# Whole pairs first: listing 128-row pairs of one expert ahead of mixed 64-row halves

### What does this kernel compute?

```python
h = _L0_tok_ref(x, ...)          # batch norm, 3x3 depthwise convolution, 64x64 linear: 4 images of 4096 tokens
h = concatenate([cls_tok, h])    # 4 x 4097 rows of 64
h = h + _L0_attn_ref(_layernorm(h), Wqkv, bqkv)      # linear attention with decay
h = h + _L0_ffn_ref(_layernorm(h), Wr, br, W1, b1, W2, b2)
# _L0_ffn_ref: 64 experts, the two best for each token
logits = xf @ Wr + br
topk_logits, topk_idx = jax.lax.top_k(logits, 2)
gates = jax.nn.softmax(topk_logits, axis=1)
combine = zeros((T, E)).at[arange(T)[:, None], topk_idx].add(gates)
for e in range(64):
    hid = jax.nn.relu(xf @ W1[e] + b1[e])            # 64 -> 128
    y = hid @ W2[e] + b2[e]                          # 128 -> 64
    out = out + combine[:, e:e + 1] * y
```

### Which lines change?

The number of whole pairs of halves is computed for each extent (64 experts and one spare), and the list is laid out with all pairs first and the single halves after them, so it is built over twice as many entries. The row count guarantees that the first three laps of eight units (24 of 40 units) hold pairs only. For them SP issues four loads of 128 rows instead of eight of 64, ACT stages four weight blocks and DVE none, PE makes products over 128 rows, and DVE adds four bias blocks. The last two laps are unrolled with the old half-by-half code. Of the empty rows' fills, POOL does 9 instead of 19, SP 28 instead of 26 and ACT 28 instead of 20, 16 of them after the list's load. The constant matmuls wait for other events at the start of the first phase (32 in place of 26), and 16 stand between the phases, where none was.

```diff
@@ -79,6 +79,9 @@
 STAGED_V = 2
 RING = 8
 LAPS = UNITS // RING
+WHOLE_LAPS = (-(-OUT_ROWS // HALF) - EXT) // UH // RING
+EXT2 = 2 * EXT
+assert LAPS * RING == UNITS
...
+        def arrived_a(n):
+
+            if whole(n):
+                return UB * 16 * (n + 1)
+            return UB * 16 * WHOLE_LAPS + UH * 16 * (n + 1 - WHOLE_LAPS)
+
+        def arrived_b(n):
+            return 16 * (n + 1)
+
+        def whole(n):
+
+            return not isinstance(n, int) or n < WHOLE_LAPS
+
+        def units(eng, *stages, looped=LAPS):
 
 
             def step(n, r):
@@ -399,10 +416,10 @@
                         f(n - 1, r - lag + RING)
             for r in range(RING):
                 step(0, r)
-            with eng.Fori(1, LAPS) as n:
+            with eng.Fori(1, looped) as n:
                 for r in range(RING):
                     step(n, r)
-            for u in range(UNITS, UNITS + max(lag for lag, _ in stages)):
+            for u in range(looped * RING, UNITS + max(lag for lag, _ in stages)):
...
-        PADS_SP, PADS_ACT = 26, 46
+        PADS_SP, PADS_ACT = 28, 56
...
             def load_a(n, r):
-                sp.load(half_regs, tbl_row[0:1, 1, bass.ds(unit(n, r) * UH, UH)])
-                at = [sp.snap(half_regs[k], min_val=0, max_val=EMPTY // HALF) for k in range(UH)]
+                if whole(n):
+                    sp.load(half_regs[0:UB], entries(1, n, r).rearrange("o (k h) -> o k h", h=2)[:, :, 0])
+                else:
+                    sp.load(half_regs, entries(1, n, r))
                 if later(n):
                     sp.wait_ge(a_sent[r], UB * 16 * n)
-                for k in range(UH):
-                    half = slice(k % 2 * HALF, (k % 2 + 1) * HALF)
-                    sp.dma_start(xin[r][half, k // 2, 0:ROW0],
-                                 by_half[bass.ds(at[k], 1)].rearrange("o p c -> p (o c)")).then_inc(a_in[r], 16)
+                if whole(n):
+                    for k in range(UB):
+                        row = sp.snap(half_regs[k], min_val=0, max_val=EMPTY)
+                        sp.dma_start(xin[r][:, k, 0:ROW0], slots[bass.ds(row, P)]).then_inc(a_in[r], 16)
+                else:
+                    for k in range(UH):
+                        half = slice(k % 2 * HALF, (k % 2 + 1) * HALF)
+                        row = sp.snap(half_regs[k], min_val=0, max_val=EMPTY)
+                        sp.dma_start(xin[r][half, k // 2, 0:ROW0], slots[bass.ds(row, HALF)]).then_inc(a_in[r], 16)
             for r in range(RING):
                 load_a(0, r)
             sp.wait_ge(s_dense, 10)
...
-            with sp.Fori(1, LAPS) as n:
+            with sp.Fori(1, WHOLE_LAPS) as n:
+                for r in range(RING):
+                    load_a(n, r)
+            for n in range(WHOLE_LAPS, LAPS):
...
-            keep_busy(12)
-            pe.wait_ge(s_tbl, PADS)
+            keep_busy(18)
+            pe.wait_ge(tbl_in_row, 16)
+            for p in range(HOMES):
+                pe.wait_ge(s_sent[p], GROUPS // HOMES * TILES * 16)
             keep_busy(6)
-            pe.wait_ge(s_tbl, TBL)
-            keep_busy(6)
-            pe.wait_ge(tbl_in_row, 16)
-            keep_busy(2)
-
-            def turn_unit(arrived, per, turned, copied):
+            pe.wait_ge(filled, 16 * (PADS_ACT + 1))
+            pe.wait_ge(filled_pool, 16 * (EXT - PADS_ACT))
+            keep_busy(8)
...
                 def hidden(n, r):
                     u = unit(n, r)
                     pe.wait_ge(copied, u + 1)
-                    pe.wait_ge(staged_v, u + 1)
+                    if staged_v and not (by_whole and whole(n)):
+                        pe.wait_ge(staged_v, u + 1 - (WHOLE_LAPS * RING if by_whole else 0))
                     pe.wait_ge(staged_s, u + 1)
                     if older(n, r):
                         pe.wait_ge(relud, u - 1)
                     bank = (ps_q, ps_k)[r % 2]
-                    for k in range(UH):
-                        m = pe.matmul(bank[:, k * HALF:(k + 1) * HALF], wst[r % 4][0:ONE + 1, k, 0:HID],
-                                      xT[r % 2][0:ONE + 1, k * HALF:(k + 1) * HALF], start=True, stop=True)
+                    span = P if by_whole and whole(n) else HALF
+                    for k in range(W // span):
+                        m = pe.matmul(bank[:, k * span:(k + 1) * span], wst[r % 4][0:ONE + 1, k, 0:HID],
+                                      xT[r % 2][0:ONE + 1, k * span:(k + 1) * span], start=True, stop=True)
                     m.then_inc(hidden_done, 1)
...
+            hidden_a, outs_a = products_unit(True, a_xT, a_wv, a_ws, a_hid, a_hmm, a_y, a_ymm)
+            hidden_b, outs_b = products_unit(False, b_xT, b_wv, b_ws, b_hid, b_hmm, b_y, b_ymm)
+            units(pe, (0, turn_unit(a_in, arrived_a, a_turn, a_xT)), (1, hidden_a), (2, outs_a), looped=WHOLE_LAPS)
+            keep_busy(8)
+            pe.wait_ge(a_y, UNITS)
+            keep_busy(4)
+            for r in range(RING):
+                pe.wait_ge(a_sent[r], LAPS * UB * 16)
+            keep_busy(4)
+            units(pe, (0, turn_unit(b_in, arrived_b, b_turn, b_xT)), (1, hidden_b), (2, outs_b))
...
+            v.tensor_scalar(rounded, halves, 0.5, -0.25, ALU.mult, ALU.add).then_inc(s_tbl, 1)
+            b(PADS + 7)
+            v.tensor_scalar(rounded, rounded, ROUND, None, ALU.add).then_inc(s_tbl, 1)
+            b(PADS + 8)
+            v.tensor_scalar(size[:, 0:EXT], rounded, ROUND, 2.0, ALU.subtract, ALU.mult).then_inc(s_tbl, 1)
+            b(PADS + 9)
+            v.tensor_tensor(size[:, EXT:EXT2], halves, size[:, 0:EXT], ALU.subtract).then_inc(s_tbl, 1)
+            v.tensor_tensor(first[:, EXT:EXT2], first[:, 0:EXT], size[:, 0:EXT], ALU.add).then_inc(s_tbl, 1)
+            b(PADS + 10)
+            v.tensor_tensor_scan(ends, zero[:, 0:1].to_broadcast([P, EXT2]), size, 0.0, ALU.add, ALU.add
                                  ).then_inc(s_tbl, 1)
-            b(PADS + 5)
-            v.tensor_tensor(starts, ends, halves, ALU.subtract).then_inc(s_tbl, 1)
-            b(PADS + 6)
-
-            v.scalar_tensor_tensor(shift, ext_base, 1.0 / HALF, starts, ALU.mult, ALU.subtract).then_inc(s_tbl, 1)
-
-            def by_entry(ap, n=EXT):
+            b(PADS + 12)
+            v.tensor_tensor(starts, ends, size, ALU.subtract).then_inc(s_tbl, 1)
+            b(PADS + 13)
+            v.tensor_tensor(shift, first, starts, ALU.subtract).then_inc(s_tbl, 1)
...
+            def stage_a(n, r):
+
+                if not whole(n):
+                    stage(n, r, 0, a_ymm, a_wv)
+
+            def stage_b(n, r):
+                stage(n, r, 3, b_ymm, b_wv)
+
+            def stage(n, r, table, out_done_, staged):
+                u = unit(n, r)
+                v.load(owners[0:STAGED_V], tbl_row[0:1, table, bass.ds(u * UH, STAGED_V)])
+                if older(n, r, 4):
+                    v.wait_ge(out_done_, u - 3)
+                for k in range(STAGED_V):
+                    e = v.snap(owners[k], min_val=0, max_val=(E - 1) * WCOLS)
+                    m = v.tensor_copy(wst[r % 4][:, k, :], wall[:, bass.ds(e, WCOLS)])
+                m.then_inc(staged, 1)
+
+            def add_b2(n, r, by_whole, table, weight, done):
+                entries = tbl_row[0:1, table, bass.ds(unit(n, r) * UH, UH)]
+                span = P if by_whole and whole(n) else HALF
+                if span == P:
+                    v.load(owners[0:UB], entries.rearrange("o (k h) -> o k h", h=2)[:, :, 0])
+                else:
+                    v.load(owners, entries)
+                for k in range(W // span):
                     e = v.snap(owners[k], min_val=0, max_val=(E - 1) * C)
-                    half = slice(k % 2 * HALF, (k % 2 + 1) * HALF)
-                    acc = xin[r][half, k // 2, ACC:ROW1]
-                    m = v.scalar_tensor_tensor(acc, b2s[half, bass.ds(e, C)], weight(k // 2)[half], acc,
+                    first, block_ = k * span % P, k * span // P
+                    half = slice(first, first + span)
+                    acc = xin[r][half, block_, ACC:ROW1]
+                    m = v.scalar_tensor_tensor(acc, b2s[half, bass.ds(e, C)], weight(block_)[half], acc,
                                                ALU.mult, ALU.add)
                 m.then_inc(done, 1)
...
-            pad_extents(act, PADS_SP + 8, PADS_ACT, filled)
+            pad_extents(act, PADS_SP + 8, PADS_SP + 12, filled)
             act.wait_ge(tbl_out, 16)
             act.dma_start(tbl_row[:, 0:3], tbl_dram[0:3].rearrange("a p k -> a (p k)").unsqueeze(0)
                           ).then_inc(tbl_in_row, 16)
+            pad_extents(act, PADS_SP + 12, PADS_ACT, filled)
...
-            def stages(table, out_done_, staged):
+            def stages(table, by_whole, out_done_, staged):
                 def stage(n, r):
                     u = unit(n, r)
-                    act.load(act_owners, tbl_row[0:1, table, bass.ds(u * UH + STAGED_V, UH - STAGED_V)])
```

(110 more changed lines are left out.)

14 lines of the change are left out of this document (5 added, 9 removed).

### What does the profiler show before the change?

How to read it: one execution, slowest core, us unless ns; L and a number is a source line. 1 busy time by engine, 2 the same in 40 slices (tenths; PEclk the granted TensorE clock), 3 DMA queues, 4 the chain that set the end, 5 groups by cost and what they waited for, 6 DMA issues and landing times.

```text
span 912.7 us, 18963 instructions
## 1 busy us (share of the span) xinstructions
PE 768.3 (84%) x4734; PEld 628.1 (69%) x4734; DVE 662.6 (73%) x2500; ACT 463.3 (51%) x1606; POOL 474.0 (52%) x473
## 2 busy tenths in 40 slices
PE   2799999999999755668788887879729999999992
PEld 1367667666766552267688887768629999999992
DVE  4258999999999968068787887878826676666661
ACT  3466566556655620166566665655415544454440
POOL 0000455445534556506565565656645777777775
PEclk9899999999999976955555555555555555555555
DMA  8299960000000001212222222222031223222210
GB/s 271 76 316 180 168 98 21 15 16 17 21 15 15 18 18 36 53 28 67 52 62 64 58 58 56 58 62 62 27 94 45 70 73 82 69 69 69 73 31 0
DMA packets 89873, 61.22 MB, mean 67 GB/s; under 512 B 40201, under 2 KB 82260, under 8 KB 89540
## 3 DMA queue, kind: packets, MB, share of 16 engines
q1 hardware_dynamic: 72818, 41.91, 21.6%
q0 software_dynamic: 14976, 18.11, 6.7%
q10 hardware_dynamic: 2002, 0.37, 0.2%
HBM read 30.33 MB, written 33.22 MB: 70 GB/s over the span
## 4 chain that ended last, share of the span: by engine, by line
PE 50%; SPq 14%; DVE 11%; issue 10%; POOL 6%; DVEq 3%; DMA 2%; ACT 1%; POOLq 1%; ACTq 0%
SPq L477 11%; PE ps_conv L578 9%; PE ps_q L751 7%; PE ps_k L751 6%; POOL out L544 3%; DVE img L1251 3%; PE ps_o L665 2%; PE ps_tok L737 2%; PE ps_q L640 2%; PE ps_p L763 2%; PE ps_v L763 2%; PE ps_conv L737 2%; PE ps_p L652 2%; SPq L471 2%; PE ps_conv L581 2%
## 5 line engine op out<-in xcount | busy, mean ns | idle before, releaser
L519 POOL DMA_INDIRECT slot_rows<-rows,posi x128 | 143.5, 1121 | 199.5 <-DVE rows L954 163.5
L535 POOL DMA_INDIRECT second_rows<-img,ydst x160 | 162.2, 1014 | 133.6 <-DVE img L1258 95.3
L1251 DVE SCALAR_TENSOR_TENSOR img<-b2s,img 64x64 f32<-64x64 f32 x640 | 180.8, 283 | 59.4 <-DVE img L1231 23.8
L544 POOL DMA_INDIRECT out<-img,ydst x160 | 156.8, 980 | 75.2 <-issue 57.7
L1454 ACT COPY work<-wall 128x192 f32 x240 | 64.8, 348 | 79.8 <-issue 41.3
L1345 ACT ACTIVATE norms<-norms 128x64 f32<-128x64 f32 x256 | 61.6, 244 | 60.1 <-DVE norms L989 60.1
L578 PE MATMUL ps_conv<-img,wtap 128*128 128x512 f32 x192 | 89.0, 614 | 0.5 <-DVE ctop L860 0.5
L737 PE MATMUL ps_conv<-kc,img 128*65 128x128 f32 x160 | 44.6, 434 | 43.2 <-DMA img<-slot_rows 24.2
L751 PE MATMUL ps_q<-img,work 65*128 65x64 f32 x320 | 70.8, 416 | 7.7 <-ACT img L1432 6.2
L751 PEld LDWEIGHTS ps_q<-img,work 65*128 65x128 f32 x320 | 70.5, 333 | 9.2 <-ACT img L1432 6.9
L751 PE MATMUL ps_k<-img 65*128 65x64 f32 x320 | 71.0, 417 | 4.1 <-issue 4.1
(11 more groups left out here) (232 smaller groups left out, 1539.5 us busy)
## 6 DMA issues: line engine op xcount, KB each, us to landing
second_rows<-empty SPq DMA_DIRECT2D x1, 10800.0 KB, 86.6
img<-second_rows SPq DMA_DIRECT2D x40, 270.0 KB, 2.8
wall<-experts SPq DMA_DIRECT2D x1, 6144.0 KB, 20.3
img<-slot_rows SPq DMA_DIRECT2D x320, 17.8 KB
wall<-x SPq DMA_DIRECT2D x8, 512.0 KB, 10.1
second_rows<-img,ydst POOLq DMA_INDIRECT x160, 2.3
out<-img,ydst POOLq DMA_INDIRECT x160
b2s<-b_row SPq DMA_DIRECT2D x1, 2048.0 KB, 15.3
```

The lines of the kernel that those rows point to most:

```text
L519: nc.gpsimd.indirect_dma_start(slots, bass.IndirectOffsetOnAxis(posi[home(g)][:, t:t + 1], 0), rows[home(g)][:, t, :], None).then_inc(s_se ...
L535: nc.gpsimd.indirect_dma_start(slots1, bass.IndirectOffsetOnAxis(ydst[r][:, k:k + 1], 0), xin[r][:, k, :], None, bounds_check=last_slot, o ...
L544: nc.gpsimd.indirect_dma_start(out_rows, bass.IndirectOffsetOnAxis(ydst[r][:, k:k + 1], 0), xin[r][:, k, ACC:ROW1], None, bounds_check=las ...
L1251: m = v.scalar_tensor_tensor(acc, b2s[half, bass.ds(e, C)], weight(k // 2)[half], acc, ALU.mult, ALU.add)
```

### How long did it take before?

| what | before |
|---|---|
| time, median of three runs | 915.02 us |
| profiled execution: its time, its span | 914.4 us, 912.7 us |
| PE busy over the span | 768.3 us (84%) |
| DVE busy | 662.6 us (73%) |
| POOL busy | 474.0 us (52%) |
| ACT busy | 463.3 us (51%) |
| chain that ended last, by engine | PE 50%, SP's queue 14%, DVE 11%, issue 10%, POOL 6% |
| granted TensorE clock, mean | 0.689 |
| SP's issue of loads in the first phase: starts in the chain | 389.61, 390.26, 390.91 us: 0.65 us apart |
| POOL busy in 395 to 400, 400 to 405 and 405 to 410 us | 0.00, 0.00, 1.54 us (2 sends) |
| bias add of DVE in the first phase (line 1251, 64x64) | 0.28 us each; the eight of a unit 2.35 us |
| second phase: PE's first product of a unit starts in the chain | 690.75, 701.56, 712.37 us: 10.81 us for two units |

### Did it help?

Change in run time: -5.8%.

The changed kernel takes 862.21 us, the median of four runs (861.41 to 863.03), where the kernel before took 915.22 us beside it. The ratio is 0.942, with a 95% interval of 0.9403 to 0.9436: 5.8% faster. The profiled execution spans 859.8 us against 912.7 us.

A forecast was written before the change was run, and what follows sets the result against it. The prediction took POOL's sends, 5.1 us for a unit, to pace the 24 whole units of the first phase. Its sum was 915 - 41 (whole units) - 5 (buffer lead) - 2 (second phase) + 3 (start) = 870 us, range 853 to 890 us.

The forecast's parts named there:

- 41 us in all: First phase: 24 whole units at 5.1 us and 16 at 6.46 us, 226 us against 267, 41 us less.
- What then sets the pace is POOL: First phase, whole units: POOL issues a send every 1.28 us when nothing holds it, 5.1 us for a unit.
- a loss of 3 us on the way to the first loads: Before the first load: more small DVE steps, ten fills moved to ACT, eight constant matmuls after the fills, about 3 us lost.
- A lead of the buffers: End of first phase: the last sixteen units can eat up a lead of the eight buffers, perhaps 5 us less.
- The second phase: Second phase, 5.41 us steps: a clock raised by constant matmuls could bring at most 12 us, counted as about 2 us.
- The strongest way to a slower end: Unrolled units, longer list and sixteen matmuls lose over 45 us, whole units stay near 6.4 us: 925 us; chance of slower 0.04.

### Why was the prediction right, and in which steps not?

The forecast was 870 us with a range of 853 to 890 us; 862.2 us were measured.

The main cause of the gain is that the 24 whole units of the first phase go by faster: 164.2 us before the change and 123.6 us after it for the same number of units, 40.6 of 53 us. The forecast had 41 us in all, from 6.68 us, the mean of the whole phase, down to 5.1 us for 24 units and 6.46 us for the last sixteen; the first 24 in fact took 6.84 us each. That mean hides what the 40.6 us are made of: some 31 us are the even pace, 6.46 us before and 5.15 us now, and some 9 us are four long gaps of the kernel before, two of them around a wait of SP for its part of the list and two where DVE paused 2.9 and 3.1 us as its loop jumped back. The changed kernel has none of these gaps; how much of their end it owes to the unrolled laps is not shown, as unrolling alone wasn't tried. With sixteen whole units instead of 24 the kernel took 871.6 us, 9.4 us more, or 1.2 us for each of the eight, so that the pace part does go with their number.

No single part of the change makes that pace. With one part alone put back, SP and DVE each set a pace near the old one again: 64-row loads on SP 6.38 us for a unit (901.0 us in all), eight bias adds on DVE 6.26 us (893.4 us). 64-row products on PE gave 5.46 us (872.9 us), a smaller step, where the changed kernel has 5.15 us. The three losses, 39, 31 and 11 us, add up to more than the 53 us of the gain, so the reliefs are not a sum of separate gains: one engine's relief counts in full only while the others are there. ACT's weight copies (four for a unit, and none on DVE) were not put back alone.

The Trainium skill, in DMA: Bandwidth & Descriptors, section Rules for kernel authors, advises one transfer over 128 partitions in place of two over halves, since both halves share the same DMA engines. The runs here agree with the advice, 862.2 against 901.0 us; what they show as the cost is SP's issue, 47.1 us for the first 64 loads of 64 rows (with 64-row loads put back) against 23.0 us for 32 loads of 128 rows, 0.74 and 0.72 us for a load.

The step that missed: "What then sets the pace is POOL", by its 5.1 us of sends. For the sends themselves this came true: in the whole units of the changed kernel POOL sends without a pause, 5.15 us for a unit. But it is not what sets the time. DVE finishes a unit every 4.91 us there, so that POOL falls behind it, from 1.7 to 7.0 us over 22 units, and POOL makes that up in the first half units, where DVE takes 6.4 us. With three sends instead of four in every unit POOL waited 1.5 us for DVE at each, and from the first send of unit 0 to that of unit 39 the phase took 214.5 us against 214.4 us. That is one profiled execution of each kernel; the median with three sends, 857.3 us, is 5 us lower, and the profile puts its own saving behind the phase. So the time goes by DVE's own chain, whose pace of 4.9 to 5.0 us happens to lie near POOL's 5.1 us: the size was right for the wrong engine, and that was luck. DVE is held up in part by its register loads: for whole units it loads every second entry of the list, and the queue takes 1.0 to 1.1 us for four registers where eight neighbouring ones took 0.6 to 0.7 us. Whether a quicker load would speed up the kernel wasn't tried; POOL's sends alone would not forbid it, since they could trail DVE further in the whole units and catch up in the half units.

The start of the phase was forecast as a loss of 3 us on the way to the first loads, and nothing was put down for the way from there to the first send, which came 5.3 us earlier in all. The loads did begin later, at 383.7 instead of 381.7 us, and the eight constant matmuls after the fills cost 2.9 us (first send at 402.9 us, and 400.0 us without them). Of the ten fills that POOL gave up, eight went to ACT and two to SP, not all ten to ACT as the forecast had it. What was left out of the sum is that the first send needs three units loaded, and SP brought a unit in about 2.9 us instead of 6.1 us.

A lead of the buffers, which the last sixteen units could eat up, was put at 5 us; measured by the sends, these units took 6.7 us less than before. Some 2.8 us of that are POOL's backlog from the whole units, sends that were due earlier: with the 64-row loads, the eight bias adds or the 64-row products put back POOL had no backlog, and the same sixteen units took 2.5 to 2.8 us longer than in the changed kernel. Another 3.0 us are DVE's third pause at a jump of its loop, at 604 us before. That leaves 0.9 us.

The second phase was put at 2 us and brought 0.4 us. The constant matmuls between the phases delayed its first turn, from 5.4 to 7.3 us after the first phase's last send. The clock rose to 0.82 in 630 to 635 us, where without the constant matmuls between the phases it stayed at 0.50, and was back at 0.50 from 635 us on with PE busy throughout. With all constant matmuls as in the kernel before, the time was 859.5 us, 2.7 us below that of the changed kernel: the matmuls bring none of the gain and seem to cost about 3 us, though the two intervals overlap a little.

The strongest way to a slower end, unrolled units and a longer list losing over 45 us, did not show: the unrolled half units keep DVE at 6.3 to 6.4 us, a little less than the 6.4 to 6.5 us in the loop before. Nor does the 925 us that the forecast gave for that end follow from its terms: 45 us lost and 7 us won by 24 units at 6.4 instead of 6.68 us make 953 us.

### What carries over to other kernels?

Where several engines stand close together, relieve all of them in the same units; with one of them left as it was, most of the gain here could be gone (39 or 31 of 53 us): sort the work so that most units take the cheap form for loads, products and adds at once, and leave the dear form for the rest. Before naming the engine that will bind next, add up each one's new step, queue work and register loads included, and test the name by taking work off that engine alone. An engine that is never idle need not be the one that sets the time: look whether it catches up later. A mean over a whole phase hides single gaps, so look at the spacing unit by unit before putting a gain down to the cheaper unit. Matmuls that are only to raise the clock should end before the first real operand arrives; here they held PE 4.7 us past it.

### What did the runs show that was not expected?

- Four registers loaded from every second entry took DVE's queue 1.0 to 1.1 us, eight from neighbouring entries 0.6 to 0.7 us.
- In the kernel before DVE paused 2.6 to 3.1 us, with nothing to wait for in the profile, at each of the three jumps back of its first-phase loop. The changed kernel's loop jumps back once, without such a pause. The cause is open.
- PE at 36.3 busy us of 40 (450 to 490 us) did not set the pace in whole units. The Trainium skill says in Trainium Kernel Development and Optimization, section Performance Expectations, that matmul busy time is a bad metric for how close a kernel is to its roofline; these runs agree in that PE, 91% busy, could make twice as many products of half the rows, which brought it to 80.00 of 80 us, for only 0.31 us more a unit.
- Eight constant matmuls right before the first phase, and twelve after it with four more right before the second, kept full clock for only a few microseconds of real work: 1.00 in 390 to 395 us and 0.50 from 400 us, 0.82 in 630 to 635 us and 0.50 after it.
